# A graph attention layer on one core: a small write moves to another queue, and the last normalisation starts inside the main loop

## The chip, the core and the metric

The kernel runs on one NeuronCore of a Trainium2 chip. Its engines work side by side: TensorE (PE, matrix products), VectorE (DVE), ScalarE (ACT), GpSimd (POOL) and SyncE (SP), which here only issues DMAs. Each has its own list of instructions and waits for the others at semaphores. Sixteen DMA engines move data between the main memory and the core's memories; SyncE's DMAs stand in one queue of theirs, GpSimd's in another. The metric is the device time of one execution in microseconds (us).

## The reference

6250 nodes of 96 numbers (x), 200000 edges from src to dst, four heads of 24. For each edge the query of its source node is multiplied with the key of its target node, clipped and exponentiated; each source node gets the mean of its targets' values under these weights. The result is added twice over with x and normalised over its 96 numbers.

```python
q = (embeds[rows] @ qW).reshape(e, HEADS, dh)
k = (embeds[cols] @ kW).reshape(e, HEADS, dh)
v = (embeds[cols] @ vW).reshape(e, HEADS, dh)
scores = jnp.clip(jnp.einsum('ehd,ehd->eh', q, k), -10.0, 10.0)
exp_s = jnp.exp(scores)
norms = jax.ops.segment_sum(exp_s, rows, num_segments=nvar)[rows]
w = exp_s / (norms + 1e-08)
res = jax.ops.segment_sum(w[:, :, None] * v, rows, num_segments=nvar).reshape(nvar, d)
return embeds + res
...
x = _layernorm(x + _L0_gnn_ref(x, L0_gnn_qW, L0_gnn_kW, L0_gnn_vW, src, dst), axis=-1)
```

Here rows is src and cols is dst; dst is sorted. All arithmetic is float32 in the reference.

## The kernel before, in words

**Setting up.** The nodes lie in 49 tiles of 128. Keys and values of all nodes are written to a table in main memory (`kv3`, kv_table), queries are kept in the core (`q3`). The edges are cut into 112 groups of 1792.

**First stage: sorting, 56 steps of two groups.** Every edge's key and value are to be written into a row of main memory that stands with the rows of the same source tile. A step works on three ages of group pairs at once, a, b and c, and each engine's part of a step is a function `emit(a, b, c)`. The youngest pair, a, gets its places within a tile counted: TensorE's `first_slots`, then VectorE's masks and one-hot rows. The pair b is sorted by place: TensorE's `sort`, which writes `meta`; ScalarE copies the places (L931) and the other values (L932) out; TensorE turns the places (`turn_places`, L1163); ScalarE copies the turned places to `local_rows` (L938, called the small copy here); an 8 KB DMA writes them to main memory (`local_dram`, L797, the write of places); and a 1 MB DMA reads them back into all 128 partitions (`brow`, L811, the broadcast of places). The oldest pair, c, which is two steps older than b, gets its rows: VectorE compares the broadcast places with the partition's number (`pick`), a 144 KB DMA brings the part of the table that a group needs (`window_of`, L781, the window), TensorE's `kv(0)` and `kv(1)` pick the rows of the first and the second group out of it (48 products each, L1156, into two_a and two_b by turns), ScalarE copies them out in four copies a group (`rows`, L923), and GpSimd scatters them to main memory with four indirect DMAs a group (L642).

There is one window buffer a group, so the next window of a group is asked for when `kv` of this group is done. SyncE issues in this order in a step: the write of places, the first window, the broadcast, the second window. The broadcast waits until the write has landed (L804):

```python
                    sp.wait_ge(local_out, times(sp, b, 16, 16))
```

**Second stage: 236 pairs of blocks** in passes of eight (`second_phase`, `attend`; `JS` is 30 passes, the last holds four pairs, and one more drains). A pair goes through the engines with lags of up to seven slots: TensorE turns one-hot rows, fetches queries and sums messages (L1218); VectorE builds the one-hot rows, multiplies queries and keys, clips, and adds the sums into `acc` (L1569); ScalarE takes exponents; GpSimd weighs the values (L704). The last 49 blocks belong to the 49 node tiles in order, so the tiles are complete in order near the end.

**The end.** When the last sum is in, `inv` is one over the weights' sum; the 49 tiles, cut in four chunks by `CUTS`, are divided by it (chunks 0 and 1 on VectorE, 2 and 3 on GpSimd), doubled with x added (L1622), summed (L1623), squared on ScalarE (L979), rooted (L985), and normalised on VectorE (L1637). SyncE stores each chunk (L846). Every engine's end is written by hand in the order in which it stands.

## Time and profile before

| | us |
|---|---|
| median of 3 runs (1684.1 to 1687.69) | 1685.49 |
| the profiled execution | 1688.19 |
| its span, first to last instruction | 1686.3 |
| busy: TensorE / VectorE / ScalarE / GpSimd | 1467.6 / 1435.5 / 1016.1 / 911.5 |

The profiled execution is one of its own, 2.7 us above the median, and all durations below are from it. Busy time is an average over stages with different limits, so the stages are read one by one. A row of the timeline has the start in us from the span's start, the length, the engine ("SPq" is SyncE issuing a DMA: the length there is that of issuing, not of the transfer), the line of the kernel, the operation, the tile written and the tile read, the shapes and the count; in brackets stands how long the engine was idle ahead of it and what ended that. "issue" is idle time whose end the profile can't put down to an instruction.

### The profile page before, as it was taken

What the parts mean: (1) busy time and instruction counts of PE and PEld (TensorE: products, weight loads), DVE (VectorE), ACT (ScalarE), POOL (GpSimd) and SP (SyncE); (2) the same over time, 40 slices, a digit from 0 to 9 for tenths busy, and PEclk for the clock granted to TensorE, in tenths of its full rate; (3) what the DMA queues carried; (4) which work ended last, traced back from release to release, by engine and by line L of the source; (5) the groups of instructions that cost most, each with busy time, mean ns of one, the idle gap of its engine ahead of it and who ended that gap; (6) DMA issues with size and microseconds to landing.
All of it is one profiled execution on the core that took longest, in us unless ns stands there. A gap on an engine that the chain in (4) does not pass through costs nothing.

```text
span 1686.3 us, 56293 instructions
## 1 busy us (share of the span) xinstructions
PE 1467.6 (87%) x19964; PEld 1411.7 (84%) x19965; DVE 1435.5 (85%) x2978; ACT 1016.1 (60%) x1846; POOL 911.5 (54%) x764
## 2 busy tenths in 40 slices
PE   5854888888988888888779999999999999999990
PEld 3734888787878878788779999999999999999990
DVE  5889998888998898888268888888888888888887
ACT  4342666565666666556555666666666666666654
POOL 6231777676777777777724444444444444444441
PEclk8666999999999999999989999999999999999995
DMA  7672999999999999999888777777777777777732
GB/s 219 219 271 104 364 363 355 338 351 346 338 368 343 348 362 347 353 335 354 336 286 278 243 246 242 240 243 247 242 241 241 247 241 241 243 247 240 241 111 57
DMA packets 159451, 465.03 MB, mean 276 GB/s; under 512 B 36994, under 2 KB 59266, under 8 KB 152244
## 3 DMA queue, kind: packets, MB, share of 16 engines
q1 hardware_dynamic: 123572, 301.16, 55.0%
q0 software_dynamic: 35840, 163.36, 24.0%
q8 instruction: 23, 0.38, 0.1%
q14 instruction: 16, 0.13, 0.0%
HBM read 271.21 MB, written 209.73 MB: 285 GB/s over the span
## 4 chain that ended last, share of the span: by engine, by line
PE 80%; DVE 8%; issue 7%; DMA 2%; ACT 1%; SPq 1%; POOL 0%; DVEq 0%; POOLq 0%; ACTq 0%
PE two_a L1156 14%; PE two_b L1156 13%; PE meta L1218 13%; PE sum_bank L1218 12%; PE two_a L1239 7%; PE two_b L1239 7%; PE one_c L1229 3%; PE one_d L1229 3%; PE meta L1174 3%; PE one_d L1185 2%; PE sum_bank L1138 1%; DVE acc L1637 1%; DVE cols_work L1336 1%; DMA work<-sorted_rows 1%; ACT work L979 1%
## 5 line engine op out<-in xcount | busy, mean ns | idle before, releaser
L642 POOL DMA_INDIRECT sorted_rows<-work x448 | 498.3, 1112 | 214.3 <-issue 136.3
L704 POOL TENSOR_TENSOR work<-work 128x768 f32<-128x768 f32 x236 | 351.0, 1487 | 447.3 <-ACT work L960 447.3
L1156 PE MATMUL two_a<-work 128*128 128x192 bf16 x2688 | 267.7, 251 | 88.3 <-issue 87.0
L1156 PEld LDWEIGHTS two_a<-work 128*128 128x128 f16 x2688 | 219.2, 99 | 109.0 <-issue 91.6
L923 ACT ACTIVATE work<-two_a 128x768 f32<-128x768 f32 x224 | 181.5, 810 | 187.7 <-PE two_a L1156 187.7
L1156 PE MATMUL two_b<-work 128*128 128x192 bf16 x2688 | 266.6, 251 | 0.0
L969 ACT ACTIVATE work<-work 128x1024 f32<-128x1024 bf16 x236 | 247.2, 1048 | 0.0
L1218 PE MATMUL meta<-work 128*128 128x100 f32 x1888 | 236.4, 279 | 0.8 <-DVE acc L1569 0.8
L1218 PE MATMUL sum_bank<-work 128*128 128x100 f32 x1888 | 235.2, 278 | 0.0
L1602 DVE TENSOR_REDUCE work<-work 128x32 f32<-128x768 f32 x236 | 225.0, 953 | 8.2
L1156 PEld LDWEIGHTS two_b<-work 128*128 128x128 f16 x2688 | 224.8, 100 | 6.8
L1218 PEld LDWEIGHTS meta<-work 128*128 128x128 f32 x1888 | 220.2, 192 | 1.0 <-issue 1.0
L1218 PEld LDWEIGHTS sum_bank<-work 128*128 128x128 f32 x1888 | 219.9, 192 | 0.0
L960 ACT ACTIVATE work<-work 128x32 f32<-128x32 f32 x236 | 54.2, 230 | 261.5 <-DVE work L1586 261.5
L923 ACT ACTIVATE work<-two_b 128x768 f32<-128x768 f32 x224 | 181.7, 811 | 48.2 <-PE two_b L1156 46.6
L1579 DVE TENSOR_TENSOR work<-work,node_row 128x1024 bf16<-128x1024 bf16 x236 | 161.4, 684 | 19.8 <-ACT work L953 19.8
L1593 DVE TENSOR_TENSOR work<-two_a,work 128x768 f32<-128x768 f32 x118 | 112.9, 957 | 42.5 <-PE two_a L1239 42.5
L1593 DVE TENSOR_TENSOR work<-two_b,work 128x768 f32<-128x768 f32 x118 | 113.0, 958 | 42.3 <-PE two_b L1239 42.3
L1239 PE MATMUL two_a<-q,work 128*128 x2832 | 141.9, 208 | 4.6 <-ACT work L966 4.6
L1239 PE MATMUL two_b<-q,work 128*128 x2832 | 140.3, 207 | 0.0
L1239 PEld LDWEIGHTS two_a<-q,work 128*128 128x128 bf16 x2832 | 130.2, 98 | 5.4 <-issue 5.2
L1239 PEld LDWEIGHTS two_b<-q,work 128*128 128x128 bf16 x2832 | 129.2, 98 | 0.0
(228 smaller groups left out, 2188.7 us busy)
## 6 DMA issues: line engine op xcount, KB each, us to landing
work<-sorted_rows SPq DMA_DIRECT2D x472, 392.0 KB, 3.5
work<-sorted_local SPq DMA_DIRECT2D x56, 1024.0 KB
sorted_rows<-pad_rows SPq DMA_DIRECT2D x49, 392.0 KB, 4.5
work<-kv_table SPq DMA_DIRECT2D x112, 144.0 KB
sorted_rows<-work POOLq DMA_INDIRECT x448
kv_table<-work SPq DMA_DIRECT2D x12, 576.0 KB, 3.4
work<-in_x SPq DMA_DIRECT2D x12, 192.0 KB, 4.2
sorted_local<-work SPq DMA_DIRECT2D x56, 8.0 KB
```

The lines of the kernel that those rows point to most:

```text
L642: pool.indirect_dma_start(out=rows_dram, out_offset=bass.IndirectOffsetOnAxis(ap=place_now[:, p, u, b:b + 1], axis=0), in_=payload[:, p, u ...
L704: pool.tensor_tensor(now[:, :, 0:D].rearrange("p c (h f) -> p c h f", h=HEADS), blk[:, k, :, :, D:2 * D].rearrange("p m c (h f) -> p (m c) ...
L923: act.activation(payload[:, p, u, KPART * part:KPART * (part + 1), 0:2 * D].rearrange("p (b k) w -> p b k w", b=2), kv_ps[part % 2], ACT.C ...
L960: act.activation(msg[:, k % MSGS, :, D:AW], clipped[:, k], ACT.Exp).then_inc(exp_made[k % PSEM], 1)
L969: act.activation(hot_f[:, k % HOTF], hot[:, k % HOTS], ACT.Copy).then_inc(hotf_made[k % PSEM], 1)
L1156: mm = pe.matmul(to, picked[:, u % 2, k * P:(k + 1) * P], window[:, u, :, n, :], start=(n == 0), stop=(n == 2))
L1218: mm = pe.matmul(sums[k % 2][:, m, :], hot_f[:, k % HOTF, m * BLK + c, :], msg[:, k % MSGS, m * BLK + c, :], start=(c == 0), stop=(c == BL ...
L1229: mm = pe.transpose(turned[k % 2][:, c, :], hot[:, k % HOTS, c, :], ident_b[:])
L1239: mm = pe.matmul(q_ps[k % 2][:, m, c, :], hot_T[:, k % 2, m * BLK + c, :], q3[:, bass.ds(tile, 1), i, :].rearrange("p a d -> p (a d)"), st ...
L1579: dve.tensor_tensor(hot[:, k % HOTS].rearrange("p c (n i) -> p c n i", i=TWIN), tags[:, k].unsqueeze(2).to_broadcast([P, CH, P // TWIN, TW ...
L1593: dve.tensor_tensor(qk.rearrange("p (m c) d -> p m c d", m=PAIR), q_ps[k % 2], blk[:, k, :, :, 0:D], ALU.mult).then_inc(qk_made[k % PSEM], 1)
L1602: dve.tensor_reduce(score[:, k], qk.rearrange("p c (h f) -> p (c h) f", h=HEADS), AX.X, ALU.add).then_inc(score_made[k % PSEM], 1)
```

## The change

Two places are changed.

**In a step of the first stage**, the write of places is issued by ScalarE and not by SyncE; ScalarE makes the small copy and issues the write behind the first group's four copies, not ahead of them; TensorE turns the places between `kv(0)` and `kv(1)`, not ahead of both; SyncE has no write and no wait for the small copy any more.

**At the end**, the 49 tiles are cut at `HEAD` = 32. The sums of the first 32 tiles are complete when pair 226 is added, in slot 1 of the last full pass. VectorE inverts their weights' sums there; GpSimd divides them in six pieces, five in slots 2 to 6 of that pass behind its products and one behind the pass; VectorE doubles and sums them in two halves between the last additions; ScalarE squares them and normalises 24 of the tiles itself; the remaining 17 tiles are finished by VectorE, squares included. ScalarE loads the table for roots ahead of its squares. `inv`, `stat` and one more word lie in `pad_rows`, which is not used any more by then. The stores are six and a rest instead of four and a rest.

```diff
-    CUTS = (0, 15, 29, 41, NT)
-    CHUNKS = list(zip(CUTS, CUTS[1:]))
-    DIVIDED = (2, 3)
+    HEAD_SLOT = 1
+    HEAD = PAIR * (SBI * (JS - 1) + HEAD_SLOT - LA + 1) - FULL
+    CHUNKS = [(0, HEAD // 2), (HEAD // 2, HEAD), (HEAD, NT)]
+    STORED = (0, HEAD // 4, HEAD // 2, HEAD * 3 // 4, HEAD, (HEAD + NT) // 2, NT)
+    PIECES_OF_HEAD = 6
+    PIECE_SLOTS = (2, 3, 4, 5, 6)
+    HEAD_CUTS = [HEAD * n // PIECES_OF_HEAD for n in range(PIECES_OF_HEAD + 1)]
...
GpSimd
+                    if last_turn(j, drain) and s in PIECE_SLOTS:
+                        piece_of_head(PIECE_SLOTS.index(s))
+            def piece_of_head(n):
+                if n == 0:
+                    pool.wait_ge(stat_made, STAT_INV)
+                divide(pool, HEAD_CUTS[n], HEAD_CUTS[n + 1]).then_inc(divided, 1)
...
SyncE, emit
-                if b is not None:
-                    half = bass.ds(low_bits(sp, b, 1), 1)
-                    sp.wait_ge(local_rows_made, plus(sp, b, 1))
-                    sp.sem_inc(sp_turn, 1)
-                    sp.dma_start(local_dram[half].rearrange("o r p -> (o r) p"), local_rows[0:QUAD * NCH, :]
-                                 ).then_inc(local_out, 16)
                 if c is not None and following:
                     window_of(0, los[0], at_c)
                 if b is not None:
+                    half = bass.ds(low_bits(sp, b, 1), 1)
                     sp.wait_ge(local_out, times(sp, b, 16, 16))
...
ScalarE, emit
+                if c is not None:
+                    rows(0)
                 if b is not None:
                     if not zero(b):
                         act.wait_ge(local_out, times(act, b, 16))
                     act.wait_ge(local_turned, b1)
                     act.activation(local_rows[0:QUAD * NCH, :], turned_v[0:QUAD * NCH], ACT.Copy).then_inc(local_rows_made, 1)
+                    if not (isinstance(b, int) and b < 2):
+                        act.wait_ge(brow_in, times(act, b, 16, -16))
+                    act.wait_ge(local_rows_made, b1)
+                    act.dma_start(local_dram[bass.ds(low_bits(act, b, 1), 1)].rearrange("o r p -> (o r) p"),
+                                  local_rows[0:QUAD * NCH, :]).then_inc(local_out, 16)
                 if c is not None:
-                    rows(0)
                     rows(1)
...
ScalarE, the end
+            act.activation(root_warm, ones_f[:, 0:1], ACT.Sqrt)
...
+            def normed(lo, hi):
+                for t in range(lo, hi):
+                    act.activation(acc[:, t, 0:D], acc[:, t, 0:D], ACT.Identity, bias=stat[:, 5, t:t + 1],
+                                   scale=stat[:, 4, t:t + 1]).then_inc(y_made, 1)
...
             squares(0)
             squares(1)
             root(0)
+            act.wait_ge(stat_made, STAT_BIAS[0])
+            normed(*PARTS[0])
             root(1)
+            normed(*PARTS[1])
+            act.wait_ge(stat_made, STAT_BIAS[1])
+            lo, hi = PARTS[2]
+            normed(lo, (lo + hi) // 2)
             root(2)
+            normed((lo + hi) // 2, hi)
...
TensorE, emit
+                if c is not None:
+                    kv(0)
                 if b is not None:
                     turn_places()
                 if c is not None:
-                    kv(0)
                     kv(1)
...
VectorE, attend
+                    if last_turn(j, drain) and s == HEAD_SLOT:
+                        k = s - LA + SBI
+                        dve.wait_ge(acc_made[k % PSEM], P2 * (JS - 2) + k // PSEM + 1)
+                        inverse(0, HEAD).then_inc(stat_made, 1)
+                    if last_turn(j, drain) and s == SBI - 1:
+                        dve.wait_ge(loads, 48 + 32)
+                        doubled_x(0)
+                        means(0)
+                    if drain and s == 0:
+                        doubled_x(1)
+                    if drain and s == 1:
+                        means(1)
...
VectorE, behind the last sum
+            link(inverse(lo, hi))
+            link(divide(dve, lo, hi))
+            dve.wait_ge(square_made, SQUARES[0])
+            variances(0)
+            doubled_x(2)
+            link(summed(2))
+            offsets(0)
+            dve.wait_ge(square_made, SQUARES[1])
+            variances(1)
+            link(dve.tensor_tensor(y, y, stat[:, 1, lo:hi].unsqueeze(2).to_broadcast([P, hi - lo, D]), ALU.add))
+            link(dve.tensor_tensor(squared, y, y, ALU.mult))
+            offsets(1)
+            link(dve.tensor_reduce(stat[:, 2, lo:hi], squared, AX.X, ALU.add))
+            variances(2)
+            for t in range(*PARTS[3]):
+                ins = dve.tensor_scalar(acc[:, t, 0:D], acc[:, t, 0:D], stat[:, 1, t:t + 1], stat[:, 4, t:t + 1],
+                                        ALU.add, ALU.mult)
...
+            for lo, hi in PARTS[4:]:
+                y = acc[:, lo:hi, 0:D]
+                dve.tensor_tensor(y, y, stat[:, 4, lo:hi].unsqueeze(2).to_broadcast([P, hi - lo, D]), ALU.mult
+                                  ).then_inc(tail_made, 1)
```

How the instructions stand. First ScalarE, in one step of the first stage, before: the copy of the other values (L932), the small copy (L938, meta to work), the small tag copy (L919) and the first group's four copies (L923).

```order
L932 ACTIVATE work<-meta 128x96
L936 REGISTER_ALU
L938 ACTIVATE work<-meta 32x128
L493 ISA
L919 REGISTER_ALU
L919 ISA
L919 ACTIVATE work<-work 128x16
L467 REGISTER_ALU
L923 ACTIVATE work<-two_a 128x4x192
L923 ACTIVATE work<-two_b 128x4x192
L923 ACTIVATE work<-two_a 128x4x192
L923 ACTIVATE work<-two_b 128x4x192
```

The same place of the changed kernel; its lines are L933 for the tag copy, L937 for the four copies, L954 for the small copy and L958 for the write of places.

```order
L933 ACTIVATE work<-work 128x16
L475 REGISTER_ALU
L937 ACTIVATE work<-two_a 128x4x192
L937 ACTIVATE work<-two_b 128x4x192
L937 ACTIVATE work<-two_a 128x4x192
L937 ACTIVATE work<-two_b 128x4x192
L952 REGISTER_ALU
L954 ACTIVATE work<-meta 32x128
L956 REGISTER_ALU
L958 DMA sorted_local<-work 32x128
L933 ISA
L933 ACTIVATE work<-work 128x16
```

The small copy has moved behind the four copies, and the write of places stands on ScalarE behind it.

Then SyncE, one step before: the write of places (L797), the first window (L781), the broadcast (L811), the second window.

```order
L501 TENSOR_LOAD base_i
L502 ISA
L797 DMA sorted_local<-work 32x128
L781 ISA
L781 DMA work<-kv_table 128x576
L803 ISA
L811 DMA work<-sorted_local 128x4096
L781 ISA
L781 DMA work<-kv_table 128x576
```

And the changed kernel's step, where the window's line is L798 and the broadcast's L822.

```order
L509 TENSOR_LOAD base_i
L510 ISA
L798 ISA
L798 DMA work<-kv_table 128x576
L814 ISA
L822 DMA work<-sorted_local 128x4096
L798 ISA
L798 DMA work<-kv_table 128x576
```

The write is gone from SyncE; windows and broadcast keep their order.

Last VectorE around the last additions to `acc` (sums come from meta and sum_bank by turns), before: the last four additions and the first operations of the end, with the inverse of all 49 tiles' weights (196 elements) behind the last addition.

```order
L1569 TENSOR_TENSOR acc<-acc,meta 128x100
L1567 ISA
L1569 TENSOR_TENSOR acc<-acc,meta 128x100
L1567 ISA
L1569 TENSOR_TENSOR acc<-acc,sum_bank 128x100
L1567 ISA
L1569 TENSOR_TENSOR acc<-acc,sum_bank 128x100
L1610 TENSOR_SCALAR work<-acc 128x196
L1611 RECIPROCAL work<-work 128x196
L540 TENSOR_TENSOR acc<-acc,work 128x15x96
L1622 SCALAR_TENSOR_TENSOR acc<-cols_work,acc 128x15x96
L1623 TENSOR_REDUCE work<-acc 128x15
```

The changed kernel has doubled sums (L1661) and means (L1665, L1666) of 16 tiles between the additions (L1603); this is the place from the last addition of pair 232 on to the first of pair 234.

```order
L1601 ISA
L1603 TENSOR_TENSOR acc<-acc,meta 128x100
L1661 SCALAR_TENSOR_TENSOR acc<-cols_work,acc 128x16x96
L1665 TENSOR_REDUCE pad_rows<-acc 128x16
L1666 TENSOR_SCALAR pad_rows<-pad_rows 128x16
L1601 ISA
L1603 TENSOR_TENSOR acc<-acc,sum_bank 128x100
L1601 ISA
L1603 TENSOR_TENSOR acc<-acc,sum_bank 128x100
L1661 SCALAR_TENSOR_TENSOR acc<-cols_work,acc 128x16x96
L1601 ISA
L1603 TENSOR_TENSOR acc<-acc,meta 128x100
```

Work on the first 32 tiles has moved ahead of the last additions; what follows the last one handles 17 tiles.

## Rows read from the trace of the kernel before

**Rows 1.** The page: span and number of instructions.

```profile
span 1686.3 us, 56293 instructions
```

**Rows 2.** Two stretches: us, each engine's busy time (instructions), clock, DMA share, GB/s.

```profile
200.00:800.00 600.00, 517.49 (x7295) 488.00 (x7293) 534.77 (x1175) 368.43 (x637) 438.83 (x393) 0.98 0.97 350
900.00:1600.00 700.00, 697.35 (x10092) 697.14 (x10090) 617.78 (x1262) 463.59 (x844) 313.72 (x211) 1.00 0.73 245
```

**Rows 3.** DMA issues from 200 to 800 us: count, KB each.

```profile
work<-sorted_local SPq DMA_DIRECT2D x49, 1024.0 KB
```

**Rows 4.** Timeline, one step of the first stage and the start of the next.

```profile
505.41 1.15 PE L1156 MATMUL two_a<-work 128*128 128x192 bf16 x12 [1.47 <-issue]
...
506.08 0.33 SPq L811 DMA_DIRECT2D work<-sorted_local  x1
...
509.78 0.34 SPq L781 DMA_DIRECT2D work<-kv_table  x1
...
511.37 0.27 ACT L938 ACTIVATE work<-meta 32x128 f16<-32x128 f16 x1 [0.38 <-PE meta L1163]
...
512.09 0.32 SPq L797 DMA_DIRECT2D sorted_local<-work  x1
...
515.87 0.81 ACT L923 ACTIVATE work<-two_b 128x768 f32<-128x768 f32 x1 [0.18 <-PE two_b L1156]
...
517.97 1.51 PE L1156 MATMUL two_a<-work 128*128 128x192 bf16 x12 [2.06 <-issue]
...
518.64 0.33 SPq L811 DMA_DIRECT2D work<-sorted_local  x1
...
530.54 1.15 PE L1156 MATMUL two_a<-work 128*128 128x192 bf16 x12 [0.73 <-issue]
```

**Rows 5.** SyncE's waits from 200 to 800 us: total us, times, longest.

```profile
SPq L804 <- DMA sorted_local<-work: 80.1, 48, 2.6
```

**Rows 6.** Timeline of SyncE, the first step of all.

```profile
139.81 0.32 SPq L797 DMA_DIRECT2D sorted_local<-work  x1
141.26 0.33 SPq L811 DMA_DIRECT2D work<-sorted_local  x1
```

**Rows 7.** GpSimd's groups, 200 to 800 us: busy us, mean ns, idle before.

```profile
L642 POOL DMA_INDIRECT sorted_rows<-work x393 | 439.1, 1117 | 161.5 <-issue 88.0 <-DVE work L1470 42.4 <-ACT work L923 31.0
```

**Rows 8.** VectorE's groups from 1600 to 1633 us, ten pairs: one of two alike.

```profile
L1593 DVE TENSOR_TENSOR work<-two_b,work 128x768 f32<-128x768 f32 x5 | 4.8, 958 | 1.8 <-PE two_b L1239 1.8
```

**Rows 9.** Timeline of the end.

```profile
1640.30 0.26 DVE L1569 TENSOR_TENSOR acc<-acc,meta 128x100 f32 x1
...
1640.58 1.49 POOL L704 TENSOR_TENSOR work<-work 128x768 f32<-128x768 f32 x1 [1.36 <-ACT work L960]
...
1645.06 0.26 DVE L1569 TENSOR_TENSOR acc<-acc,sum_bank 128x100 f32 x1 [0.15 <-DVE acc L1569]
...
1645.35 0.36 DVE L1610 TENSOR_SCALAR work<-acc 128x196 f32<-128x196 f32 x1
...
1645.74 1.38 DVE L1611 RECIPROCAL work<-work 128x196 f32<-128x196 f32 x1
...
1647.20 6.46 POOL L540 TENSOR_TENSOR acc<-acc,work 128x1152 f32<-128x1152 f32 x2 [5.13 <-DVE work L1611]
...
1648.85 3.47 DVE L1622 SCALAR_TENSOR_TENSOR acc<-cols_work,acc 128x1440 f32<-128x1440 f32 x1
...
1652.35 1.65 DVE L1623 TENSOR_REDUCE work<-acc 128x15 f32<-128x1440 f32 x1
...
1654.62 0.36 ACT L979 ACTIVATE work<-acc,work 128x96 f32<-128x96 f32 x1
...
1655.71 1.56 DVE L1622 SCALAR_TENSOR_TENSOR acc<-cols_work,acc 128x1344 f32<-128x1344 f32 x1
...
1679.88 2.01 DVE L1637 TENSOR_SCALAR acc<-acc,work 128x96 f32<-128x96 f32 x8 [0.28 <-ACT work L985]
...
1682.33 0.46 SPq L849 DMA_DIRECT2D out<-acc  x1
```

More of the change, by code:

```diff
@@ L708, in weigh @@
                             ALU.mult).then_inc(msg_made[k % PSEM], 1)
+                    if last_turn(j, drain) and s in PIECE_SLOTS:
[4 more added lines that the diff above has]
+                divide(pool, HEAD_CUTS[n], HEAD_CUTS[n + 1]).then_inc(divided, 1)
             second_phase(pool, weigh)
-            pool.wait_ge(stat_made, STAT_INV)
-            for c in DIVIDED:
-                divide(pool, c).then_inc(divided, 1)
+            for n in range(len(PIECE_SLOTS), PIECES_OF_HEAD):
+                piece_of_head(n)
         @block.sync
@@ L841, in _ @@
             blocks(JS - 1)
-            for c, (lo, hi) in enumerate(CHUNKS):
-                sp.wait_ge(y_made, hi)
+            for n, (lo, hi) in enumerate(PARTS):
+                if n < 3:
+                    sp.wait_ge(y_made, hi)
+                else:
+                    sp.wait_ge(tail_made, n - 2)
                 full = min(hi, FULL_NT)
@@ L1605, in _, with summed, means @@
+            def summed(c):
+                lo, hi = CHUNKS[c]
+                link(dve.tensor_reduce(stat[:, 0, lo:hi], acc[:, lo:hi, 0:D], AX.X, ALU.add))
+                return dve.tensor_scalar(stat[:, 1, lo:hi], stat[:, 0, lo:hi], -1.0 / D, None, ALU.mult)
+            def means(c):
+                summed(c).then_inc(stat_made, 1)
             second_phase(dve, attend)
             last_j, last_k = divmod(NPAIR - 1, SBI)
-            dve.wait_ge(acc_made[last_k % PSEM], P2 * last_j + last_k // PSEM + 1)
@@ L1610, in _ @@
[L1610 to L1624 removed]
+            lo, hi = CHUNKS[2]
@@ L1634, in normed @@
                 dve.wait_ge(square_made, ROOTS[c])
-                for t in range(lo, hi):
-                    y = acc[:, t, 0:D]
-                    ins = dve.tensor_scalar(y, y, stat[:, 1, t:t + 1], stat[:, 4, t:t + 1], ALU.add, ALU.mult)
-                    ins.then_inc(y_made, 1)
-            means(0)
-            means(1)
+                dve.tensor_tensor(stat[:, 5, lo:hi], stat[:, 1, lo:hi], stat[:, 4, lo:hi], ALU.mult).then_inc(stat_made, 1)
+            dve.wait_ge(acc_made[last_k % PSEM], P2 * last_j + last_k // PSEM + 1)
```

71 lines of the change are left out of this document (34 added, 37 removed).

## The prediction

> **What bounds the kernel now.** I read the page's span first [rows 1], then the busy times by stretch [rows 2]. They part the run in two. The window from 200 to 800 us lies in the first stage, which sorts edges, two groups a step, 56 steps; there the 16 DMA engines are 0.97 busy and TensorE is not full (517 of 600 us). From 900 to 1600 us the second stage walks block pairs and TensorE alone is full (697 of 700). The change touches the steps of the first stage, and the end behind the second; the pair loop itself is left alone.
>
> *A step.* The list of DMA issues counts 49 broadcasts of places in 600 us [rows 3], so a step takes 600 / 49 = 12.24 us. The timeline of one step [rows 4] shows what closes its circle. Let T be when TensorE starts the second group's rows (505.41, 517.97, 530.54; the idle time ahead of it, 1.47, 2.06 and 0.73, is put down to "issue", which here can only be the window's landing), K when it ends the first group's rows (ScalarE copies the last of them out at 515.87), B when SyncE issues the 1 MB broadcast (506.08, 518.64). SyncE issues the window for the next second group at 509.78, behind the broadcast of 506.08 on the same queue, and it lands only for 517.97. The 8 KB write of places is issued at 512.09, behind both; the next broadcast waits for it until 518.64, 6.55 us. Over these 600 us SyncE spent 80.1 us in 48 such waits for the write [rows 5]. So B stands 0.7 us behind T, the next T stands 11.9 us behind B (517.97 - 506.08, 530.54 - 518.64; 12.24 - 0.7 = 11.5 as a mean), and the circle is broadcast, window, write, broadcast. TensorE's own way from T to the next K is 515.87 - 505.41 = 10.5 us, under the 12.24, so it has 1.8 us to spare.
>
> *The end.* Rows 9 run from the last pairs to the last store. The last sum is added at 1645.32, and from there to 1681.89 VectorE and ScalarE hand one another means, squares, roots and products; then 4.4 us of store. Nothing of it lies beside the pair loop, where VectorE waits 0.35 us a pair (1.8 us over 5 pairs) [rows 8] and GpSimd is busy 314 of 700 us [rows 2].
>
> **The change part by part. First stage.** The write goes out from ScalarE, behind the first group's four copies and one small copy; TensorE turns the places behind the first group's rows; SyncE no longer waits for the small copy ahead of its first window. TensorE's gain is the wait and turn ahead of K, 0.1 to 0.25 us of the 10.5: taken as 10.3 from T to K.
>
> Now B hangs on K instead of on T. ScalarE ends the fourth copy at K + 0.04 + 0.81 (515.87 and its length, the 0.04 an estimate from the copies that follow TensorE without a wait); the small copy took 0.27 [rows 4]; with 0.1 for the wait on itself the write is issued at K + 1.25. What a write takes from ScalarE's queue no row shows. Bounds: 1.45 us from issue to the broadcast's issue, where nothing else was in flight (139.81 to 141.26) [rows 6], and 6.55 us behind broadcast and window [rows 4]. Nothing of its own queue is ahead of it now and it has to pass only what each DMA engine has in hand, so I take 2.9, nearer the idle row. Then B = K + 4.15; before it was 518.64 - 515.83 = K + 2.8 here (K is 0.04 ahead of the copy of 515.87), and K + 2.5 by the means (1.8 of spare time and 0.7). *The broadcast is issued 1.6 us later against TensorE's work, not sooner.* The DMA issue on ScalarE (0.3 us where SyncE does it, by the lengths in the same rows) stands ahead of the second group's copies, whose first source is ready 1.2 us behind T (the first 12 products, 1.15), that is 3 us behind K: hidden as long as TensorE waits over half a microsecond for its window; without that cover it is 0.5 us a step.
>
> What that costs depends on what sets the 11.5 us from B to the next T. The engines are 0.97 busy, so a step holds 0.97 x 12.24 = 11.9 us of DMA work, which the change doesn't alter. GpSimd, which issues the scatters, is near its end as well: 8 x (1.117 + 0.30) = 11.3 us a step, and it waits for VectorE and ScalarE only 73 us in 49 steps [rows 7]. If broadcast and window take long because the scatters in flight share the engines, the 1.6 us of later start are spent on scatters that would have stood in the way afterwards, the time from B to T falls to about 10, and a step stays at (10.3 + 4.15 + 10.1) / 2 = 12.3 (two steps are one circle: T to K 10.3, K to B 4.15, B to T). If it stays at 11.5 it is (10.3 + 4.15 + 11.5) / 2 = 13.0. I take the first, 0 us, because the busiest resource of the stage keeps its work; the ends are -0.3 us a step (11.9, no idle DMA) and +0.75, times 52 full steps: -16 to +39 us.
>
> At this place the Trainium skill speaks against the change: "DMA: Bandwidth & Descriptors", section "Issuing engines are not separate DMA queues", says that DMAs issued from several engines run on the same 16 DMA engines and interleave, so that issuing elsewhere saves only issue time. No row of the trace has a DMA from ScalarE. By it the write would still take its 6.55 us; that is rival 3. The same page's section "Queues, rings and completion order" has each DMA engine take turns between queues, by which the write would pass soon, as I took it.
>
> **The new end.** (a) In the last full pass, slot 1, VectorE inverts the norms of tiles 0 to 31: 128 of 196 elements of 0.36 + 1.38 us [rows 9], 1.2 us. TensorE is full and VectorE has 0.35 us a pair, so about 0.9 us reaches the loop. (b) GpSimd divides these 32 tiles in six pieces of about 512 elements between its products, 1.0 us each by the 1.49 for 768; with 314 us busy of 700 it has 1.8 us idle in a pair of 3.3, so I cost it at nothing. If VectorE is held by them, it is 0.5 us each in the three slots that still build a mask, 1.5 us. (c) Between the last adds VectorE doubles and sums both halves of the head: two additions of 1536 elements at 1.56 / 1344 us each, 1.8; two sums at 1.65 / 1440 with 0.2 for the small one, 2.0. The pair's add that ended at 1640.56 ends at 1641.5; 0.8 (half of the 1.49 us of GpSimd's product that may hold it) + 1.8 + 2.0 + add 0.7 + 1.8 + 0.7 + 2.0 + 0.7 puts the last add at 1652.0 instead of 1645.3. (d) Behind it VectorE has 17 tiles (1632 elements) left: norms 0.7, divide 1.9 (as the addition, 1.56 / 1344), variance 0.45 (two small operations, an estimate from the 0.36 for 196 elements), double 1.9, sum 2.1, offset 0.2, variance 0.45, subtract 1.9, square 1.9, offset 0.2, sum 1.9, variance 0.45, eight products of 0.25, then 0.9 and 1.0: 18.0 us, end at 1670.0 against 1681.9. (e) ScalarE: 32 squares of 0.36 from 1646.1 to 1657.7, before VectorE needs the first root at 1659; 20 normalised tiles of at most 0.36 each between offsets and roots fit too; the table load falls into its idle time behind the last exponent. (f) The store behind it 4.4 us, with 0.5 more as its last two parts now come 1 us apart. Sum: 11.9 - 0.5 = 11 us less. Bounds: every wait in (a) to (c) at its worst, and the squares late: 6 less; nothing held: 13 less.
>
> A rule of the skill bears on (b) and (c). The row first: the same addition took 3.47 us for 1440 elements while GpSimd divided, and 1.56 us for 1344 without it [rows 9]. "SBUF — State Buffer", section "SBUF: two separate sides", has GpSimd and a VectorE instruction with two SBUF inputs lock each other out whole. By it each of the six pieces can hold VectorE for its full length, 6 us in all, and the end would be 5 less instead of 11; that is inside rival 2.
>
> **Sum.** The profiled run took 1688.19 us, its span 1686.3; the median is 1685.49, 2.7 below the profiled time. 11 us less and an unchanged first stage: 1677.2 against 1688.19, and 1674.5 as a median; I say 1675.
>
> **Rivals.** *1, slower: the later broadcast decides.* Its place is SyncE's wait for the write in each step. For it: the two rows with different places of B against K (506.08, 518.64) have the same 11.9 us to the next T; and a longer wait ahead of T slows TensorE (after 2.06 us its next 12 products took 1.51 instead of 1.15 us [rows 4]). Against: a DMA share of 0.97 leaves 0.4 us a step to lose before the engines themselves run idle. A step of 12.9 gives 52 x 0.65 = 34, less 11: 1708. It decides from where B lies over 0.4 us a step later than its time to T shrinks. *2, no change: the end gives little,* as VectorE is held by GpSimd and the last add comes later by what is saved, or the steps lose what the end gains (0.2 us each): 1680 to 1690, say 1685. *3, slower: the write doesn't pass sooner on its own queue.* B = K + 1.25 + 6.55 = K + 7.8; most scatters are through by then, B to T about 9: (10.3 + 7.8 + 9) / 2 = 13.55, 68 us, less 11: 1742. Against it stands the idle row. *4, faster than forecast: the circle through one queue is what costs,* and with the write out of it a step falls to the DMA work, 11.9: 16 to 18 us, with the end 1657.
>
> **How the numbers follow.** Forecast 0.40 (its own range 1668 to 1681), rival 1 0.25, rival 2 0.13, rival 3 0.06, rival 4 0.16. Faster by over 0.2%, which is 3.4 us and about what a measurement of this kernel can tell from no change: 0.38 of the forecast and all of rival 4, 0.54. Same: 0.02 + 0.10 of rival 2 + 0.01, 0.13. Slower: 0.24 + 0.03 + 0.06, 0.33. The range reaches from rival 4 with a microsecond or two more from the end, 1654, to rival 1, 1708; outside lie rival 3 and the upper half of rival 1's spread.
>
> **What would show it.** In the new profile: broadcasts 12.2 us apart and issued about 4 us behind the first group's last product (2.5 before); the write's issue on ScalarE's queue followed by the broadcast 2.5 to 3.5 us later; from there 10 us to the second group, with a DMA share still at 0.97. 12.9 us apart with a share of 0.92 is rival 1, 7 us from write to broadcast rival 3, 11.9 apart rival 4. At the end: last add about 7 us later than before, 18 us of VectorE behind it without waits on ScalarE, 4 to 5 us of store. I am wrong if the steps move by over 0.2 us either way, or if VectorE stands idle for roots.

## The result and the profile after

Eight runs of each kernel: 1713.15 us median for the changed kernel, 1687.88 us for the kernel before, ratio 1.0156 with a 95% interval of 1.0140 to 1.0172. It is slower by about 26 us; 1675 was forecast, and the range ended at 1708. The profiled execution took 1709.25 us with a span of 1707.5 us, against 1686.3 [rows 1].

The busy times of the two stretches, as in [rows 2]; the columns are stretch and length, then busy time and instruction count of each engine, the granted clock, the DMA share and GB/s:

```profile
200.00:800.00 600.00, 506.56 (x6993) 480.50 (x6991) 513.38 (x1128) 349.98 (x611) 418.19 (x376) 0.94 0.92 334
900.00:1600.00 700.00, 698.31 (x10112) 698.07 (x10109) 618.46 (x1264) 462.75 (x842) 313.07 (x211) 1.00 0.74 245
```

The second stage is as before. In the first, the DMA share fell from 0.97 to 0.92 and the clock from 0.98 to 0.94. The count behind POOL is of scatters, eight a step: 376 in 600 us are 47.0 steps of 12.77 us, against 393 and 12.21 before. Over 52 full steps that is 29 us, and the same reduction in the last pass of the second stage stands 30.4 us later than before (1653.38 against 1622.95). So the first stage lost about 30 us, and the new end gave about 9 back (30.4 - 21.2, the difference of the spans).

The timeline, three steps of TensorE's second group, with SyncE's and ScalarE's queues (start, length, instruction, and in brackets the idle time ahead of it):

```profile
496.53 1.15 PE L1189 MATMUL two_a<-work 128*128 128x192 bf16 x12
...
497.57 0.31 ACTq L958 DMA_DIRECT2D sorted_local<-work  x1
...
499.99 1.15 PE L1189 MATMUL two_b<-work 128*128 128x192 bf16 x12
...
502.75 0.33 SPq L822 DMA_DIRECT2D work<-sorted_local  x1
...
503.26 5.16 SPq L798 DMA_DIRECT2D work<-kv_table  x2
...
509.01 0.31 ACTq L958 DMA_DIRECT2D sorted_local<-work  x1
...
511.90 1.15 PE L1189 MATMUL two_a<-work 128*128 128x192 bf16 x12 [3.83 <-issue]
...
512.89 1.98 PE L1189 MATMUL two_b<-work 128*128 128x192 bf16 x12
...
514.24 0.33 SPq L822 DMA_DIRECT2D work<-sorted_local  x1
...
514.66 2.02 PE L1189 MATMUL two_a<-work 128*128 128x192 bf16 x12
...
516.52 1.15 PE L1189 MATMUL two_b<-work 128*128 128x192 bf16 x12
...
517.84 6.03 SPq L798 DMA_DIRECT2D work<-kv_table  x2
...
523.37 1.15 PE L1189 MATMUL two_a<-work 128*128 128x192 bf16 x12
...
524.45 0.31 ACTq L958 DMA_DIRECT2D sorted_local<-work  x1
...
528.14 0.33 SPq L822 DMA_DIRECT2D work<-sorted_local  x1
...
534.93 1.15 PE L1189 MATMUL two_a<-work 128*128 128x192 bf16 x12 [0.65 <-issue]
```

Take these against the step of [rows 4]. T is at 496.53, 511.90, 523.37 and 534.93. The broadcast goes out 5.2 us behind the write (497.57 to 502.75, 509.01 to 514.24), not 2.9, and once 3.7 (524.45 to 528.14). The next T stands 9.2, 9.1 and 6.8 us behind the broadcast, against 11.9 in [rows 4]. The steps are uneven: 15.4, 11.5, 11.6. In the long one TensorE idles 3.83 us ahead of T, and behind the first 12 products the next two dozens take 1.98 and 2.02 us, not 1.15.

What makes a step long stands in these rows too. The second group's window is asked for when the group's last product is done. In the step of 496.53 that is at 501.14 (499.99 + 1.15), but SyncE stands at the write until 502.75; so the window goes out at 503.26 (its row takes in the next one), 0.5 us behind the broadcast, and T comes 8.6 us after it. In the next step the last product ends at 517.67, 3.4 us behind the broadcast; the window goes out at 517.84, and T comes 5.5 us after it.

The waits of SyncE's queue (sum, times, longest), and TensorE's waits:

```profile
SPq L815 <- DMA sorted_local<-work: 217.2, 46, 5.9
...
PE two_a L1189 <- issue: 85.0, 34, 6.3
```

The last of these, before:

```profile
PE two_a L1156 <- issue: 79.5, 47, 2.7
```

SyncE stood 217.2 us behind the write in 46 steps, 4.7 us each; before it was 80.1 in 48 [rows 5]. TensorE's wait ahead of T comes in 34 of 47 steps and reaches 6.3 us; in sum it is little more than before, where it came in 47 steps and reached 2.7 us. So the waits became uneven rather than more. The chain of waits has the long ones, at every third step or so:

```profile
303.43 3.96 issue
341.04 4.21 issue
379.74 4.57 issue
...
419.16 3.92 issue
456.88 2.65 issue
```

For the tables below I took T, K and B out of each trace's timeline for steps 9 to 50 and averaged. Before: B = K + 2.48, B to next T 11.49, T to K 10.6 (4.46 + 1.89 + 4.21), step 12.28. After: the write K + 1.08, from there to the broadcast 4.49, B = K + 5.56, B to T 9.12, T to K 10.9, step 12.80. The circle still closes: (10.9 + 5.56 + 9.12) / 2 = 12.8. In 14 of these 42 steps of the changed kernel the broadcast goes out behind the second group's last product, in none of the kernel before; from the window's issue to T it is then 8.7 us, and 6.5 in the other 28, and the steps are 14.5 and 11.9 us. Eleven of the twelve waits ahead of T of over 3 us come behind such a broadcast.

The end of the changed kernel, the rows that answer to [rows 9]: inversion, GpSimd's first piece and the mask beside it, the first doubling and GpSimd's product beside it, the last sum, VectorE's last products and SyncE's last store:

```profile
1654.24 0.22 DVE L1653 TENSOR_SCALAR pad_rows<-acc 128x128 f32<-128x128 f32 x1
...
1654.49 0.95 DVE L1654 RECIPROCAL pad_rows<-pad_rows 128x128 f32<-128x128 f32 x1
...
1658.04 1.00 POOL L549 TENSOR_TENSOR acc<-acc,pad_rows 128x480 f32<-128x480 f32 x1
...
1658.35 1.23 DVE L1613 TENSOR_TENSOR work<-work,node_row 128x1024 bf16<-128x1024 bf16 x1
...
1672.19 1.75 DVE L1661 SCALAR_TENSOR_TENSOR acc<-cols_work,acc 128x1536 f32<-128x1536 f32 x1
...
1672.29 2.99 POOL L716 TENSOR_TENSOR work<-work 128x768 f32<-128x768 f32 x1 [0.41 <-ACT work L980]
...
1681.79 0.26 DVE L1603 TENSOR_TENSOR acc<-acc,sum_bank 128x100 f32 x1 [0.15 <-DVE acc L1603]
...
1697.52 1.92 DVE L1711 TENSOR_TENSOR acc<-acc,pad_rows 128x768 f32<-128x768 f32 x2
1701.82 1.36 SPq L863 DMA_DIRECT2D out<-acc  x1
```

The last sum is added at 1682.05, VectorE ends at 1697.52 + 1.92 = 1699.44, the span at 1707.5.

### The profile page after: what moved, and what is told of

Its sections match the earlier page's. It is cut to its first block, busy times and chain, and to the rows that moved or that the text cites. A ratio compares the mean times of both kernels' runs of the same rounds, so it can differ in the third digit from the quotient of the medians.

```text
span 1707.5 us, 56304 instructions
## 1 busy us (share of the span) xinstructions
PE 1483.5 (87%) x19964; PEld 1429.7 (84%) x19965; DVE 1434.0 (84%) x2940; ACT 1014.0 (59%) x1836; POOL 912.0 (53%) x768
## 4 chain that ended last, share of the span: by engine, by line
PE 71%; DVE 14%; issue 10%; DMA 1%; SPq 1%; ACT 1%; DVEq 0%; POOL 0%; ACTq 0%; POOLq 0%
PE meta L1252 12%; PE sum_bank L1252 12%; PE two_a L1189 11%; PE two_b L1189 10%; PE two_a L1273 7%; PE two_b L1273 7%; PE one_c L1263 3%; PE one_d L1263 3%; PE one_d L1218 2%; PE meta L1207 2%; DVE work L1525 2%; DVE work L1532 2%; DVE cols_work L1370 1%; DVE work L1465 1%; DVE work L1519 1%
## 5 line engine op out<-in xcount | busy, mean ns | idle before, releaser
L1189 PE MATMUL two_a<-work 128*128 128x192 bf16 x2688 | 279.5, 258 | 104.2 <-issue 99.3
L1189 PEld LDWEIGHTS two_a<-work 128*128 128x128 f16 x2688 | 229.3, 102 | 124.7 <-issue 101.9
L937 ACT ACTIVATE work<-two_a 128x768 f32<-128x768 f32 x224 | 181.2, 809 | 209.6 <-PE two_a L1189 207.9
L1189 PE MATMUL two_b<-work 128*128 128x192 bf16 x2688 | 274.1, 255 | 0.0
L1189 PEld LDWEIGHTS two_b<-work 128*128 128x128 f16 x2688 | 233.0, 102 | 6.5
L937 ACT ACTIVATE work<-two_b 128x768 f32<-128x768 f32 x224 | 181.6, 811 | 52.4 <-PE two_b L1189 52.2
L1493 DVE TENSOR_SCALAR work<-work,node_col 128x2048 f16<-128x2048 f16 x112 | 83.6, 747 | 78.9 <-PE two_b L1189 78.6
```

The lines of the kernel that those rows point to most:

```text
L937: act.activation(payload[:, p, u, KPART * part:KPART * (part + 1), 0:2 * D].rearrange("p (b k) w -> p b k w", b=2), kv_ps[part % 2], ACT.C ...
L1189: mm = pe.matmul(to, picked[:, u % 2, k * P:(k + 1) * P], window[:, u, :, n, :], start=(n == 0), stop=(n == 2))
L1493: dve.tensor_scalar(picked[:, u % 2], brow[:, half, u, :].rearrange("p o w -> p (o w)"), node_col[:], None, ALU.is_equal).then_inc(pick_ma ...
```

## The experiments

Theory: the loss is the broadcast's place against TensorE's work. Its queue holds the next second group's window behind it, so a broadcast that goes out late delays T; nothing else in the three edits of the first stage costs. Rivals: the write's new queue costs by itself; the new places of turn, small copy and DMA issue cost by themselves; or the new end lost what it should have gained. All ratios are to the kernel before, five rounds each.

**Parts alone.** The diff taken apart: the end alone, and the three edits of the first stage alone (SyncE's, ScalarE's and TensorE's emit).

End alone, expected: 

> The kernel before with the new end alone. At the same place of the last pass the changed kernel is 30.4 us late, at its end 21.2 us: if all the loss is made in the first stage's steps, the end by itself gains those 9.2 us, 0.9945 of the time before (1678 to 1680 us). Rival: the end gains only because the loop ahead of it arrives differently, or loses part of what the steps are blamed for: 0.998 or more. My forecast's own term was 11 us, 0.9935.

Steps alone, expected: 

> The three edits of the first stage alone (the write from ScalarE's queue behind the first group's rows, the turn between the groups), with the old end. Theory: the whole loss is here, 30 us, ratio 1.018, steps of 12.8 us with 4.5 us from the write to the broadcast. Rival, the loss is shared with the end: under 20 us, 1.012.

Measured: the end alone 0.9944 (0.9927 to 0.9961), 9.4 us less; the steps alone 1.0220 (1.0193 to 1.0247), 37 us more. Their product, 1.0163, is the changed kernel's ratio within its interval. The end kept its gain; the loss is all in the steps, somewhat more of it than I expected.

**Queue and place apart.** The write from ScalarE's queue but early, with turn and small copy where they were before:

```diff
-                    sp.wait_ge(local_rows_made, plus(sp, b, 1))
...
-                    sp.dma_start(local_dram[half].rearrange("o r p -> (o r) p"), local_rows[0:QUAD * NCH, :]
...
                     act.activation(local_rows[0:QUAD * NCH, :], turned_v[0:QUAD * NCH], ACT.Copy).then_inc(local_rows_made, 1)
...
+                    act.dma_start(local_dram[bass.ds(low_bits(act, b, 1), 1)].rearrange("o r p -> (o r) p"),
+                                  local_rows[0:QUAD * NCH, :]).then_inc(local_out, 16)
                 if c is not None:
                     rows(0)
```

Expected: 

> Only the queue is changed: ScalarE makes the small copy ahead of the first group's rows as before and issues the write right behind it; TensorE turns the places ahead of both groups as before. The write is issued some 4 us ahead of K, as before, but not behind broadcast and window. Theory 'place' (what costs is where the broadcast stands against K): the write takes about 4.5 us as in the changed kernel, the broadcast comes at K+0.6 instead of K+2.5, and the step falls to 11.9 (the DMA work of a step, or TensorE's and GpSimd's own ways of 10.7 and 11.3): 18 us less, 0.989. Rival 'queue' (a write from ScalarE's queue is what costs): no gain or a loss, 1.0 to 1.02. Rival 'engines' (whatever is issued sooner waits for the same scatters): 0.998 to 1.002.

And the reverse, the three edits with the write handed back to SyncE:

```diff
                     window_of(0, los[0], at_c)
                 if b is not None:
...
+                    sp.wait_ge(local_rows_made, plus(sp, b, 1))
...
+                    sp.dma_start(local_dram[half].rearrange("o r p -> (o r) p"), local_rows[0:QUAD * NCH, :]
+                                 ).then_inc(local_out, 16)
                     sp.wait_ge(local_out, times(sp, b, 16, 16))
```

Expected: 

> Only the place is changed: TensorE turns the places between the groups and ScalarE makes the small copy behind the first group's rows, as in the changed kernel, but SyncE issues the write, behind the first group's window and right ahead of the broadcast's wait. Theory 'place': as slow as the three edits together, 1.015 to 1.02, the write 4 to 5 us. Rival 'queue': the write stands behind one window of 144 KB only, takes under 3 us, and most of the loss is gone, 1.005 or less.

Measured: 0.9956 (0.9943 to 0.9968) early from ScalarE's queue; 1.0282 (1.0262 to 1.0301) late from SyncE's. With 1.0220 for late from ScalarE's, the four corners say that the queue gains in both places (0.4 and 0.6%) and the place loses on both queues (2.6 and 2.8%; the 2.8 is more than I expected). The rival 'queue' falls. The busy times of the first stage, steps alone, queue alone and place alone in this order:

```profile
200.00:800.00 600.00, 497.71 (x6905) 472.88 (x6904) 506.95 (x1116) 347.32 (x603) 411.24 (x370) 0.94 0.92 331
```

```profile
200.00:800.00 600.00, 525.67 (x7421) 495.01 (x7419) 541.25 (x1187) 375.41 (x648) 446.88 (x400) 0.98 0.97 356
```

```profile
200.00:800.00 600.00, 499.10 (x6793) 473.06 (x6792) 499.52 (x1100) 339.04 (x594) 408.41 (x365) 0.93 0.91 326
```

Steps of 12.97, 12.00 and 13.15 us by the scatters (4800 / 370, / 400, / 365). Of my own numbers for the early write two missed: it took 5.2 us, not 4.5 (6.4 before), and the time from B to T rose to 12.4 as B came 1.3 us sooner, so that only 0.2 us a step were gained.

**The late broadcast by itself, and everything else without it.** First, the three edits with a broadcast that takes the places written a step earlier and so waits for no fresh write:

```diff
-    local_dram = nc.dram_tensor("sorted_local", (2, QUAD * NCH, P), F16).ap()
+    local_dram = nc.dram_tensor("sorted_local", (4, QUAD * NCH, P), F16).ap()
...
-                    sp.wait_ge(local_out, times(sp, b, 16, 16))
+                    earlier = 0 if zero(b) else plus(sp, b, -1)
+                    quarter = bass.ds(low_bits(sp, earlier, 3), 1)
+                    sp.wait_ge(local_out, 16 * NQ if isinstance(b, int) and b == NQ - 1 else times(sp, earlier, 16, 16))
...
```

Expected: 

> The three edits of the first stage, old end, with the broadcast taking the places that were written a step earlier (four places in DRAM instead of two), so that it waits for no fresh write; its output is not the reference's. Turn, small copy and write stay where the edits put them. Theory 'late broadcast' (all of the 37 us come from the broadcast standing at K+5.5, and that from the write's 4.5 us ahead of it): the broadcast goes out at about K+0.3, the step falls to about 12.0, 0.99 to 0.998. Rival 'place of the small work' (the turn between the groups, ScalarE's copy and issue ahead of the second group's copies): the loss stays, 1.01 or more.

Then the early write of 'queue only', and a second write of the same places behind the first group's rows, for which the broadcast waits:

```diff
                     rows(0)
+                if b is not None:
+                    act.dma_start(shadow_dram[bass.ds(low_bits(act, b, 1), 1)].rearrange("o r p -> (o r) p"),
+                                  local_rows[0:QUAD * NCH, :]).then_inc(shadow_out, 16)
...
                     sp.wait_ge(local_out, times(sp, b, 16, 16))
...
+                    sp.wait_ge(shadow_out, times(sp, b, 16, 16))
```

Expected: 

> The opposite: turn and small copy ahead of both groups and the write from ScalarE's queue early, as in the run where only the queue was changed; behind the first group's rows ScalarE writes the same places once more to another DRAM tensor, and the broadcast waits for that write too. So the broadcast alone is late. Theory 'late broadcast': B at K+5.5 again, steps of 12.9 us with long ones among them, 1.015 to 1.025. Rival 'place of the small work': 0.995 to 1.005, as with the queue alone.

Measured: 0.9946 (0.9932 to 0.9960) without the wait, 1.0141 (1.0124 to 1.0157) with the late broadcast alone. Their first stages, in this order:

```profile
200.00:800.00 600.00, 513.75 (x7462) 490.28 (x7460) 540.83 (x1188) 377.16 (x652) 451.63 (x404) 0.98 0.98 360
```

```profile
200.00:800.00 600.00, 515.78 (x7044) 484.83 (x7039) 516.71 (x1137) 356.96 (x615) 421.05 (x379) 0.95 0.95 339
```

The whole loss goes with the write's wait though turn, small copy and issue stay where the edits put them; and it comes back, in a milder form, where only the broadcast is late (apart from one more 8 KB write and its issue on ScalarE). The rival 'place of the small work' falls. The second write took 4.3 us, about what the write takes in the changed kernel, but it was issued at K + 0.04 and not at K + 1.08, as no small copy stands ahead of it there; so B is K + 4.35, not 5.5, and the loss is smaller with it. The kernels together:

| kernel | B behind K | B to next T | step by scatters | DMA share | ratio |
|---|---|---|---|---|---|
| no write wait | 1.12 | 12.64 | 11.88 | 0.98 | 0.9946 |
| queue only | 1.20 | 12.38 | 12.00 | 0.97 | 0.9956 |
| before | 2.48 | 11.49 | 12.21 | 0.97 | 1 |
| late only | 4.35 | 10.03 | 12.66 | 0.95 | 1.0141 |
| steps only | 5.52 | 9.57 | 12.97 | 0.92 | 1.0220 |
| place only | 5.84 | 9.46 | 13.15 | 0.91 | 1.0282 |

As a mean, each microsecond by which B is later costs a step about a quarter of one, on both sides of where the kernel before stands: (13.15 - 11.88) / (5.84 - 1.12) = 0.27 over all, (12.97 - 12.21) / (5.52 - 2.48) = 0.25 from before to steps only, 0.16 from queue only to before. The time from B to T takes up some two thirds of a delay ((12.64 - 9.46) / 4.72), not all of it.

**What stands behind the broadcast.** SyncE issues the second group's window ahead of the broadcast; on the kernel before and on the three edits:

```diff
-                    window_of(0, los[0], at_c)
+                    for u in range(QUAD):
+                        window_of(u, los[u], at_c)
...
-                if c is not None and following:
-                    for u in range(1, QUAD):
-                        window_of(u, los[u], at_c)
```

Expected on the kernel before: 

> The kernel before, with SyncE issuing the next second group's window ahead of the broadcast, not behind it (the broadcast then comes behind the second group's last product, some 4 us later than before). Theory 'behind the broadcast' (the broadcast costs only by the window that stands behind it on its queue; the places themselves are wanted two steps later): T no longer hangs on B, the idle time ahead of T goes, the step falls to about 11.9: 0.989. Rival 'place of the broadcast' (a later broadcast costs by itself): slower, 1.02 or more, as the three edits were with a broadcast 3 us later.

Expected on the three edits: 

> The same exchange on top of the three edits of the first stage, old end. Theory 'behind the broadcast': the 37 us of the three edits go, and the time is that of the exchange on the kernel before, 0.985 to 0.995. Rival: a loss of 1.01 or more stays, from the write's 4.5 us or from a broadcast that now comes too late for the places.

Measured: 0.9953 (0.9934 to 0.9972) and 0.9942 (0.9922 to 0.9961). The broadcast is now later than in any kernel of the table (B = K + 6.1 and 6.6), and there is no loss; the rivals fall, though on the kernel before I had expected 0.989. So a late broadcast costs only where the window comes after it. The first stage, the waits of SyncE's queue, TensorE's wait ahead of its products and three links of the chain of waits with the three edits and the exchange:

```profile
200.00:800.00 600.00, 516.75 (x7469) 488.37 (x7467) 544.55 (x1191) 359.91 (x655) 461.00 (x403) 1.00 0.97 360
```

```profile
SPq L799 <- DMA sorted_local<-work: 8.0, 12, 1.2
```

```profile
PE two_a L1154 <- issue: 20.2, 47, 1.2
```

```profile
710.31 13.91 DMA sorted_rows<-work
733.89 14.57 DMA sorted_rows<-work
757.42 14.53 DMA sorted_rows<-work
```

The wait for the write is 8.0 us in 12 steps, not 218 in 46; and the clock is full. The window still takes 6.7 us in the mean from its issue to T (7.5 with the three edits alone), but none of TensorE's waits is long. The chain now goes through scatters of 14 to 15 us, so I take it that the DMA engines, 0.97 busy, set the step of 11.91 us; no run isolates that. The gain of 0.3 us a step is not all kept: from the first stage's last product to the second stage TensorE idles

```profile
838.98 1.03 PE L1228 MATMUL one_c<-ident_b,work 128*128 128x128 bf16 x8 [17.66 <-DVE work L1578]
```

17.66 us, 6 us more than the 11.62 of the kernel before, while the last scatters drain.

**The same window on another queue.** ScalarE issues it, ahead of its last copy of the second group, with the broadcast left as it was:

```diff
                         group_done(act, kv_made[part], u, done_c)
+                        if u == QUAD - 1 and part == KPARTS - 1 and (not isinstance(c, int) or c + 1 < NQ):
+                            lo = words(act, window_regs, base_i, times(act, c, QUAD, QUAD + u), N - 1)[0]
+                            act.dma_start(window[:, u].rearrange("p x a b -> p (x a b)"), kv3[bass.ds(lo, P), :]
+                                          ).then_inc(window_in[u], 16)
```

Expected on the kernel before: 

> The kernel before, with the next second group's window issued from ScalarE's queue, ahead of its last copy of the second group (ScalarE waits for that product anyway); the broadcast stays where it was. Theory 'behind the broadcast': the window lands in a few us (4 to 5 on that queue, by the write) and T never waits, a step of 11.9 or less, bounded by DMA (0.97 x 12.24) and TensorE (10.7): 0.985 to 0.99. Rival 'engines': the window takes as long as behind the broadcast since the scatters are in its way on every queue: 0.997 to 1.003.

Expected on the three edits: 

> The window from ScalarE's queue on top of the three edits, old end. Theory 'behind the broadcast': the loss of 37 us goes whole, 0.985 to 0.995, although write and window now share ScalarE's queue. Rival: the loss stays in part (1.005 or more), because the write's 4 to 5 us and ScalarE's later second group make it, not the window behind the broadcast.

Measured: 0.9988 (0.9976 to 1.0000) and 1.0141 (1.0117 to 1.0166). My theory as I had put it expected the loss to go whole; 24 of 37 us stayed, and both ratios lie where I had put the rivals. The write's time and ScalarE's later second group can't be the reason, as the exchange left both in place and had no loss. The timeline of the latter shows why (broadcast, window, T):

```profile
512.88 0.33 SPq L805 DMA_DIRECT2D work<-sorted_local  x1
...
515.02 0.37 ACTq L919 DMA_DIRECT2D work<-kv_table  x1
...
522.47 1.15 PE L1160 MATMUL two_a<-work 128*128 128x192 bf16 x12 [2.20 <-issue]
```

The window is issued on its own queue 2.1 us behind the broadcast, and T waits for it until 522.47, 7.45 us, as it does behind the broadcast on SyncE's queue (from issue to T 7.2 in the mean of the changed kernel, 7.1 in the mean of this one). What counts is less which queue than whether the 1 MB broadcast has been issued ahead of the window. The Trainium skill, "DMA: Bandwidth & Descriptors", has both halves of this: by "Issuing engines are not separate DMA queues" all run on the same 16 engines and interleave, and by "Queues, rings and completion order" each engine goes round its queues packet by packet, so that a queue of one's own is a turn and no right of way. These 7.45 us agree. On the kernel before, the window also went out later, 0.82 us behind the second group's last product where SyncE took 0.17, and ScalarE's copies stood 51.1 us, 41 times, behind nothing but issue; the step stayed at 12.2 us:

```profile
ACT work L927 <- issue: 51.1, 41, 1.7
```

**Both together.** The exchange on the changed kernel, and on the end alone:

Expected on the changed kernel: 

> The changed kernel with SyncE issuing the second group's window ahead of the broadcast. If end and steps add up: 0.9942 (the three edits with this exchange) x 0.9944 (the end) = 0.9886, 1668 us, better than both kernels. If the ends overlap with what the exchange gains: 0.992 or more.

Expected on the end alone: 

> The kernel before with the new end and that exchange, without the three edits. 0.9953 x 0.9944 = 0.9897, 1670 us; the three edits with the exchange would then be worth 0 to 0.2% at best. If the edits help once the window stands ahead (TensorE's turn out of its way), it is 3 us or more slower than the changed kernel with the exchange.

Measured: 1664.19 us, 0.9877 (0.9860 to 0.9893), and 1662.15 us, 0.9870 (0.9853 to 0.9888). Both beat both kernels, by 1.2 to 1.3% against the kernel before. Between them no difference can be told: with the window in front the three edits of the first stage are worth nothing that these runs can tell.

## Why the prediction missed

*The step that failed* is the first stage at 0 us, and in it two terms. One is the size of the write: "so I take 2.9, nearer the idle row". It took 4.49 us in the mean, nearer the loaded row (6.55) than the idle one (1.45). That put B at K + 5.56, not K + 4.15. The issue itself was right: K + 1.08 against 1.25.

The other is the argument that a later broadcast costs nothing: "the 1.6 us of later start are spent on scatters that would have stood in the way afterwards, the time from B to T falls to about 10", with a step of 12.3. The time did fall, to 9.12, but B had come 3.1 us later, and 2.4 of these came back. By the table's mean, 0.25 us a step for each microsecond, the sum with a full return would have been wrong even for a write of 2.9 us: 1.65 us would cost 0.4 a step, 21 us (an estimate; no run has that write). What the sum in means could not hold is the order: in one step of three the broadcast now comes so late that the window is due already and has to go out right behind it, and such a step is 14.5 us long. "The busiest resource of the stage keeps its work" proved nothing: the DMA share of 0.97 became 0.92. That TensorE's stalls starve the engines of scatters later is my reading; the shares of the stretches from 496.5, 511.9 and 523.4 us, 0.98, 0.97 and 0.88, fit it.

A third term was small: T to K, 10.3 in the sum, was 10.9; in the kernel before it was 10.6. The products behind a long stall ran at the lower clock. By the sum's own form the three make (0.6 + 1.4 - 1.0) / 2 = 0.5 us a step.

*Rival 1* had the mechanism, "the later broadcast decides", with a step of 12.9, a share of 0.92 and its 34 us: measured 12.8, 0.92 and about 30. I gave it 0.25, against the row that spoke for it, the same 11.9 us to T from two places of B, and its 1708 was the end of the range. With the end's 9 instead of 11 us and a run of 1713 the range should have gone on past it. Rival 3 (the write takes 6.55 on any queue) fell: 4.49. Rival 4 (the circle through one queue costs, and without the write in it a step goes to the DMA work) was right of another change: the runs with an early broadcast or the window in front have its 11.9 to 12.0.

*The new end*: 11 us forecast, 9.4 measured alone. Term by term: (a) the inversion, 0.22 + 0.95 = 1.17 for 1.2. (b) The pieces took 1.00 us for 480 elements, and beside them two masks took 1.23 and 0.91 instead of 0.68. (c) The last add came 1682.05 - 30.4 - 1645.32 = 6.3 us later for 6.7. (d) VectorE behind it 17.4 us for 18.0. (e) The squares and roots of the head hid. So VectorE ended 12.9 us sooner, not 11.9. (f) The store failed: 8.1 us behind VectorE's end for 4.9. The last two issues alone took 1.40 and 1.36 us (1700.4 to 1703.2). The DMA engines' share and GB/s over these 18 us in 40 slices:

```profile
DMA  0000000599500099930049999999999998211000
GB/s 0 0 0 0 0 0 0 160 275 276 162 0 0 11 259 260 262 81 0 0 128 272 236 286 260 214 284 264 241 289 266 258 264 208 44 40 32 0 0 0
```

From about 1699 to 1705 they run without a break at some 265 GB/s: the parts are ready closer together than they can be stored, and the time that VectorE saved is spent there.

*GpSimd and VectorE.* At the doubling, 1672.19, VectorE took the 1.75 us that the row of 1.56 / 1344 gives, and GpSimd's product beside it 2.99 instead of 1.49; at the mask of 1658.35 it was VectorE that lost, 1.23 instead of 0.68, beside a piece that ended at 1659.04. By the Trainium skill ("SBUF — State Buffer", "SBUF: two separate sides") the shared pair of ports belongs whole to whichever began first, GpSimd or a VectorE instruction with two inputs in SBUF; these rows agree to about 0.15 us (1.50 us lost of an overlap of 1.65, 0.55 of 0.69). They show what I had left out of my 6 us: only the overlap is lost, and GpSimd can be the one that pays.

How the 0.5 us a step divides can be read by cutting the step at the second group's last product. From T to there it is 4.46 us in the mean before and 4.92 after, and by the distances between the products' starts some 0.37 of this 0.46 is the lower clock. From there to the window's issue it is 0.17 and 0.62, and from the issue to the next T 7.62 and 7.22. So the mean time from the window's issue to T did not grow; the window is issued later, and TensorE works slower behind the long stalls that this makes. It also gives a reading of why they come at about every third step: a long stall holds the next last product back until the broadcast is well ahead of it, which makes the following waits short, until a broadcast falls behind the last product again. What stays open: 'late only' has 14 waits of over 3 us of which 5 come behind such a broadcast, so the order is not the whole of it there, and no run tests the clock by itself.

## What to carry to other kernels

Before a transfer is moved, look at what stands behind it on its queue: the cost of a late large DMA is that of the small urgent one behind it, and exchanging the two was worth 47 us here (1.0220 to 0.9942 on the three edits), another queue for the small one 13 (1.0141). Price a small DMA in a stage with a DMA share of 0.97 from a loaded row, not from an idle one. And a nearly full resource does not make a delay free: with irregular waits its share fell from 0.97 to 0.92 here.

## What the runs showed of the hardware

- A write of 8 KB took 4.5 (late) to 5.2 us (early) in the mean from ScalarE's queue, with nothing ahead of it there, while the DMA share was 0.92 to 0.97; 1.45 us with nothing in flight [rows 6]; 6.4 us behind broadcast and window on SyncE's queue.
- After an idle time of 3.83 us two of the four dozens of products took 1.98 and 2.02 us instead of 1.15, mostly at the lower of the two clock levels (1.2 GHz); the granted clock from 511.9 to 523.4 was 0.85. With the window in front, where no wait ahead of the products was over 2.2 us, it was 1.00 from 200 to 800 us; but in the kernel before twelve products took 1.51 us behind an idle time of 2.06 [rows 4], so the length of one wait alone does not decide it. The stretch of the changed kernel, with the columns of the windows above:

```profile
511.90:523.40 11.50, 11.50 (x150) 11.04 (x151) 7.70 (x15) 6.33 (x10) 7.41 (x7) 0.85 0.97 363
```

- What the first stage gains by running at the engines' limit is paid back in part where it ends: 17.66 us without TensorE instead of 11.62.
